# Graph network on one core: the order of ScalarE's copies and of the network's column pairs in the second and third log-sum-exp layer

## The edit

It acts on the second and third layer (`l > 0`); the first keeps its order. TensorE computes two pairs instead of four before it turns to the one-hot products, so six instead of four (third layer: instead of five) follow among them, one after every second `pick`; in the third layer the last, single column follows behind them. ScalarE copies both groups of maxima, with `relu` of pair 0 between them, then waits for the store, and takes one pair out of PSUM instead of three before the exponentials.

```diff
                                 hidden(i, b, 0)
-                                early = n_pairs if l == 0 else 4
+                                early = n_pairs if l == 0 else 2
                                 for g in range(early):
                                     product(i, b, g)
...
-                                first_out = 2 if l == 0 else 3
+                                first_out = 2 if l == 0 else 1
                                 for k, (top, which) in enumerate(((top_a, in_a), (top_b, in_b))):
...
                                     s.activation(top, rec[b][:, :, which], ACT.Copy).then_inc(copied.sem, 1)
                                     if l > 0 and k == 0:
                                         relu(i, b, 0)
-                                        s.wait_ge(net_kept.sem, i * 32 + (net_kept.base + 16 * (b + 1)))
-                                        out_of_net(i, b, 0)
                                 if l == 0:
                                     relu(i, b, 0)
-                                    s.wait_ge(net_kept.sem, i * 32 + (net_kept.base + 16 * (b + 1)))
-                                    out_of_net(i, b, 0)
-                                for g in range(1, first_out):
+                                s.wait_ge(net_kept.sem, i * 32 + (net_kept.base + 16 * (b + 1)))
+                                for g in range(first_out):
                                     out_of_net(i, b, g)
```

## The computation

```python
for i in range(3):                                   # first graph network
    src_feat = h[edge_src]
    max_val = segment_max(src_feat, edge_dst)
    sum_exp = segment_sum(exp(src_feat - max_val[edge_dst]), edge_dst)
    agg = max_val + log(sum_exp)
    h_new = relu(layer_norm(concatenate([h, agg]) @ W_l[i].T + b_l[i]))
    h = 0.5 * h + 0.5 * h_new
...
wk = relu(edge_features @ k_w1 + k_b1) @ k_w2 + k_b2 # third graph network, needed there
wv = relu(edge_features @ v_w1 + v_b1) @ v_w2 + v_b2
```

## Where the time went without the edit

| | before |
|---|---|
| time, median of 3 | 18418.71 us (18405.22 to 18433.04) |
| profiled execution, own time | 18418.14 us |
| its span in the trace | 18416.3 us |
| TensorE busy | 14178.5 us (77%) |
| VectorE busy | 13122.6 us (71%) |
| ScalarE busy | 2254.3 us (12%) |
| GpSimd busy | 12868.4 us (70%) |
| mean granted TensorE clock | 0.787 of full |

### Its profile

How to read it: one execution, slowest core, us unless ns; L and a number is a source line. 1 busy time by engine, 2 the same in 40 slices (tenths; PEclk the granted TensorE clock), 3 DMA queues, 4 the chain that set the end, 5 groups by cost and what they waited for, 6 DMA issues and landing times. The chain is left out here.

```text
span 18416.3 us, 235102 instructions
## 1 busy us (share of the span) xinstructions
PE 14178.5 (77%) x73830; PEld 8940.0 (49%) x74342; DVE 13122.6 (71%) x36985; ACT 2254.3 (12%) x3950; POOL 12868.4 (70%) x13673
## 2 busy tenths in 40 slices
PE   4555457774777759996898898893999689977997
PEld 2323333332333335555777777772555445544554
DVE  6777668886888856665887888785666566655666
ACT  2222222232333310001000000001000000000000
POOL 5777567774777657774777777774777577757776
PEclk7555567776777778887999999996888788877887
DMA  3333333332333322225999999992222222222222
GB/s 95 122 120 114 112 93 129 120 132 85 134 122 131 132 63 68 68 68 135 236 239 247 237 241 238 241 243 74 70 70 70 54 66 70 70 58 62 70 70 66
DMA packets 784180, 2225.90 MB, mean 121 GB/s; under 512 B 326562, under 2 KB 339788, under 8 KB 731388
## 3 DMA queue, kind: packets, MB, share of 16 engines
q1 hardware_dynamic: 213708, 1049.46, 17.0%
q10 hardware_dynamic: 140336, 670.41, 13.6%
q0 software_dynamic: 429504, 498.34, 12.8%
HBM read 1347.69 MB, written 869.48 MB: 120 GB/s over the span
## 5 line engine op out<-in xcount | busy, mean ns | idle before, releaser
L794 POOL DMA_INDIRECT got<-table,index x5784 | 5531.2, 956 | 1747.8 <-issue 1742.7
L655 PE MATMUL banks<-hot,parts 128*128 128x512 bf16 x18816 | 4446.7, 399 | 540.7 <-DVE kept_half L682 500.4
L794 POOL DMA_INDIRECT got<-table_a,index x3960 | 3745.7, 946 | 1192.0 <-issue 1191.2
L655 PEld LDWEIGHTS banks<-hot,parts 128*128 128x128 bf16 x19200 | 1971.7, 103 | 3004.1 <-DVE kept_half L682 563.3
L1670 PE MATMUL banks<-c_w,zt 64*128 64x256 f32 x28224 | 3350.3, 390 | 93.2 <-DVE logit L1728 48.8
L1670 PEld LDWEIGHTS banks<-c_w,zt 64*128 64x128 f32 x28224 | 2738.6, 192 | 509.9 <-DVE logit L1728 91.2
L794 POOL DMA_INDIRECT xg<-table,index x1568 | 1482.3, 945 | 543.0 <-issue 477.6
L794 POOL DMA_INDIRECT qg<-table_q,index x1568 | 1488.3, 949 | 477.8 <-issue 471.7
L881 PE MATMUL banks<-ea,w 64*128 64x256 f32 (+1 forms) x1600 | 810.1, 600 | 1205.3 <-ACT hid L1060 1177.6
L668 PE MATMUL banks<-fold,kept_half 128*128 128x64 f32 x8192 | 1423.4, 355 | 70.5 <-ACT got L690 70.5
L668 PEld LDWEIGHTS banks<-fold,kept_half 128*128 128x128 f32 x8192 | 1378.7, 267 | 107.1 <-ACT got L690 91.7
(11 more groups left out here) (380 smaller groups left out, 13609.2 us busy)
## 6 DMA issues: line engine op xcount, KB each, us to landing
hc<-in_edge ACTq DMA_DIRECT2D x1576, 288.0 KB
record<-rec SPq DMA_DIRECT2D x96, 3136.0 KB, 14.8
wg<-edge_net SPq DMA_DIRECT2D x392, 512.0 KB
record<-rec SPq DMA_DIRECT2D x96, 1617.0 KB, 5.7
edge_net<-net_out ACTq DMA_DIRECT2D x64, 2048.0 KB
record<-rec SPq DMA_DIRECT2D x29, 4032.0 KB, 18.8
got<-table,index POOLq DMA_INDIRECT x5784
edge_net<-net_out ACTq DMA_DIRECT2D x32, 2176.0 KB
```

The lines of the kernel that those rows point to most:

```text
L655: last = nc.tensor.matmul(bank[w][:, :], self.parts[:, k, j:j + 2, :].rearrange("p j f -> p (j f)"), self.hot[g][:, u, :], start=u == 0 an ...
L794: nc.gpsimd.indirect_dma_start(where[:, t, :], None, source, bass.IndirectOffsetOnAxis(ap=index[:, t:t + 1], axis=0)).then_inc(filled, 16)
```

## Timing with the edit

About level: a run takes 0.26% less time than it did.

The changed kernel takes 18370.75 us (18360.35 to 18386.36, 14 runs) against 18416.82 us (18405.22 to 18433.04, 14 runs) for the kernel before: ratio 0.9974, 95% interval 0.9967 to 0.9981. The profiled execution's span is 18369.5 us (18416.3 before).

A forecast was written before the change was run, and what follows sets the result against it. A loop of VectorE, ScalarE and TensorE was taken to pace half-rounds, with GpSimd's 45 gathers close behind. 18418.7 - 48 - 30 = 18341 us, taken as 18360 since inserted pairs may wait for ScalarE; range 18280 to 18440 us.

The forecast's parts named there:

- The third layer's term: Third layer's 32 half-rounds: about 1.5 us gained in each, 48 us, after both limits, the later one-hot blocks and store.
- The second copy leaves the store's wait: ScalarE's second copy goes ahead of the store's wait, taking nearly the whole 4.98 us a half-round off VectorE's path.
- Two more pairs among the one-hot products: TensorE's one-hot products end later: about 3.0 us a half-round in the third layer, paid in full, 3.7 in the second.
- Where the store lands in the third layer: Network's store ends about 6 us later, landing near 5664.5; exponentials behind it start near 5665.6, against 5667.1 before.
- the strongest way to the other side: Store lands after exponents are ready in most half-rounds; 64 lose about 1 us each: 18480 us; slower by over 0.2%: 0.17.
- The second layer: 18 half-rounds with gather waits keep 1.5 to 2 us per wait, about 30 us gained; the others break even.

## Looking back

### Why the time came inside the range although the term of each layer was wrong

The main cause of the measured 46 us is in the second layer. Ten of its half-rounds lasted 63 to 70 us before, because a large store left just as their last gathers were issued; after the change the two no longer meet, VectorE's path is shorter as well, and the layer is 95.1 us shorter. The third layer became 25.6 us longer, because the store of the edge network (`edge_net`, "the network's store") lands later there and the exponentials wait for it. The ends of the two layers returned about 20 us.

The prediction had 30 us gained in the second layer and 48 us in the third, and took 19 us off that sum for waits of the added pairs: 18360 us, against 18370.75 measured. The third layer's term was wrong by 74 us, with its sign, and the second layer's by 65 us. They nearly cancel, so that the sum came near was luck.

**The second copy leaves the store's wait.** Before, ScalarE copied the second group of maxima only after the network's store of the half-round before had landed, and VectorE's second subtraction waited for that copy. The prediction took nearly this whole wait off VectorE's path. That held: VectorE's waits for the copies fell from 186.3 to 15.5 us in the third layer and from 138.4 to 16.0 us in the second. But this is no gain by itself. With both copies put ahead of the store's wait and the numbers of pairs left alone, the kernel took 1.0007 times the time of before: three pairs stood between the store's wait and the exponentials, and VectorE waited 184.7 us in the third layer ahead of its first sums, against 28.6 us. With the pairs moved and the copies left where they were, it took 1.0233 times that time. The parts need each other: fewer pairs clear the way to the exponentials but send the network's store out 7 to 9 us later, and only the new order of the copies keeps that store off the second subtraction.

**Two more pairs among the one-hot products.** With two more pairs among them, TensorE's one-hot products end later, and VectorE waits for them where it masks their result (`flags`, line 774). The prediction put 3.0 us a half-round on this in the third layer. It measured 3.1 us: before, VectorE waited once for 2.3 us, and now it waits for 3.7 and for 1.7 us. This step was right. In the second layer, where the prediction had most of 3.7 us hidden behind waits for gathers, the same wait rose from 17.4 to 71.8 us in all, 1.8 us a half-round, so about half of it was hidden.

**Where the store lands in the third layer.** This term was mis-sized, and with it the sign. The prediction had the network's store leave and land about 6.3 us later in the half-round, with its 14.2 us from issue to landing unchanged, and so had 1.5 us left over in each half-round. The store left 7.4 us later and took 15.2 to 15.9 us, so it landed about 8.8 us later. VectorE's wait ahead of the first sums rose from 0.9 to 4.1 us, and a half-round became about 0.8 us longer (1931.3 against 1905.7 us over 31). The prediction had named this as the strongest way to the other side, for most of the 64 half-rounds; it came true in this layer and not in the second. That the store's wait ahead of the exponentials is the price is shown by a run that put only the first exponentials ahead of it: the third layer fell by 103.8 us to 1827.5 us, and the kernel took 0.9915 times the time of before.

**What the store's flight depends on.** SyncE stores each half-round's maxima and sums ("the record store", 3136 KB). The prediction left out that this store stands behind SyncE's load of edge features, and that load behind the last `hidden` of TensorE. Moving pairs later moved the record store in the third layer from 5.4 to 14.6 us into the half-round, 2.7 us ahead of the network's store. With the record store put ahead of the edge load in the changed kernel, the network's store took 8.3 us from issue to landing instead of 15.2 to 15.9, and the third layer fell by 75.8 us. The Trainium skill, page "DMA: Bandwidth & Descriptors", section "Queues, rings and completion order", says that each DMA engine alternates between the queues it has work for, a packet at a time. By that rule, two stores in flight delay each other; the trace agrees, since the record store too went from 9.7 us alone to 16.4 us beside the other.

**The second layer.** The prediction read 86.3 us of VectorE's waits for gathers as a slack that stays, in 18 half-rounds, gave 30 us to them, and had the others break even. Here it missed the mechanism: that the waits themselves could go was no part of it. Nearly all of the 86.3 us are ten long waits, nine of 5.4 to 8.5 us and one of 12.4 us, and they were a collision. In all ten the record store was issued 0.1 to 2.5 us before the last gather's issue ended; in the other 20 half-rounds it was issued after it. That delay also held up GpSimd's gathers in the half-round that followed, since they wait for VectorE to finish with the buffer. GpSimd then stood still for up to 9.1 us, 81.8 us in all. Two changes met here, each tried alone. In the kernel before, with the record store held back by about 5 us, the layer took 1855.5 us instead of 1903.9. In the changed kernel, with the record store put ahead of the edge load, it took 1857.8 us. With both, it took 1808.8 us, near what 45 gathers at 1.25 us allow. By these two runs about half of the 95 us comes from the shorter path of VectorE and half from a record store that nobody meant to move. The split is rough, since holding the record store back also lengthened the waits for the copies by about 40 us. In the changed kernel the late landing was back as soon as the record store was early (7.1 us from the last gather's issue to VectorE's go, 1.6 to 2.2 us otherwise).

**TensorE's clock.** The prediction kept it as it was. The granted clock over the second layer rose from 0.71 to 0.76 and over the third from 0.72 to 0.74, and TensorE was busy for 1269 us instead of 1403 in the second layer and 1314 instead of 1423 in the third. The clock alone doesn't make the gain: with the pairs moved and the copies left where they were it was 0.73 and 0.72, and that kernel was the slowest. What part it has in the two layers no run separates.

**The ends of the layers.** The prediction left these out. The first gather of the collecting stage, which reads the stored records, starts 84.1 us after the second layer's last half-round begins (74.9 before) and 93.6 after the third's (82.7), because the last record store leaves later: 20.1 us together. Of the 15.9 us more behind the third layer's last start, 10.9 are this. The other 5 us were not traced to a cause; that stretch took 12006.9 to 12035.9 us in the traces of the other runs, so 5 us are within its spread.

### What to carry to other kernels

A wait taken off an engine is a gain only if what stands between it and the next handover is shorter too; follow the path past the removed wait to the next engine's go. Moving work inside one engine's program moves every transfer that hangs on it through another queue, so list what each DMA issue waits for before you price its landing. A wait for gathers that is sometimes 0 and sometimes 8 us isn't slack: look for the large store that is issued at that moment.

### What the runs showed of the hardware

The time from issue to landing of a store depended mostly on its company. In the third layer the record store of 3136 KB took 9.7 us with only the gathers beside it and 16.4 us with the network's store of 2176 KB beside it. That store took 8.3 us with only the gathers beside it and 14.2, 15.6 or 16.5 us beside the other.

What decided whether the gathers landed late was the order of two issues. In all 48 half-rounds in which the last gather's issue ended 0.1 to 3.9 us behind the issue of the record store, the engine that waited for it went on 5.8 to 9.5 us after it. Where it ended ahead of the store's issue, by as little as 0.1 us, the engine went on at most 2.5 us after it. In one late case the gathers' queue moved no packet for the 3.8 us that were read (2905.7 to 2909.5 in the kernel before), while four more gathers were issued. Whether their requests stood behind the store's in the DMA engines or had not reached them the traces don't tell.

In the third layer the changed kernel moved 414 to 428 GB/s in the busiest slices of 7.5 us, and of the slices of 6 to 7.5 us that were read in three of the kernels none shows more than 436. The Trainium skill, page "DMA: Bandwidth & Descriptors", section "Specifications", gives 435 GB/s as the ceiling of the fabric at SBUF's ports, and the trace agrees with it to its rounding.
